# Third layer's products from float16 parts, with breaks in Pool's gathers

## The diff under test

Layer 3's normalised activations are split into a float16 high part and the float16 rest, in the space of layer 2's queries; the weights, times 64, are split likewise into `w3` during four steps of layer 2. Each float32 product becomes three float16 products (high by high, low by high, high by low) added in PSUM. The select bias is multiplied by 64 once, and the component's scale is taken out in ScalarE's copy. The weights' loads are counted with the early ones. Pool waits for each group of four position gathers to land in layer 0 and at the start of layer 2, and for each chunk of returned rows before it issues the next. The number of position gathers changes to 12 + 12 in layer 0, 8 at the start of layer 2, 3 in each of the next eight steps and 2 in the other seven, and the last 58 are issued in layer 3, 3 or 4 after each cell's select product.

```diff
-        LOADS = {..., "early": 4, "later": 5 + (3 if stop > 5 else 0)}
+        LOADS = {..., "early": 8, "later": 1 + (3 if stop > 5 else 0)}
...
             for v in range(EARLY, IN_L0):
                 pool_gather(pool, v)
+                if v % VG == VG - 1:
+                    pool_landed(pool, v // VG)
...
             for c in range(NCH):
-                if c == 3:
-                    pool.wait_ge(s_xg[0], returned(0))
+                if c:
+                    pool.wait_ge(s_xg[(c - 1) % 3], returned(c - 1))
...
-                dve.tensor_tensor(nT[:, cs(c)], nT[:, cs(c)], early, MUL).then_inc(s_norm, 1)
+                if i == 3:
+                    dve_parts3(dve, link, c, nT[:, cs(c)], early)
+                else:
+                    dve.tensor_tensor(nT[:, cs(c)], nT[:, cs(c)], early, MUL).then_inc(s_norm, 1)
...
             for v in range(IN_L0, IN_L1):
+                if v % VG == 0:
+                    pool_landed(pool, v // VG - 1)
                 pool_gather(pool, v)
...
-                    for v in range(IN_L1 + PER_STEP * (b - 1), IN_L1 + PER_STEP * b):
+                    for v in range(IN_L1 + sum(IN_STEP[:b]), IN_L1 + sum(IN_STEP[:b + 1])):
...
-            for v in range(IN_L1 + PER_STEP * (B - 1), S):
-                pool_gather(pool, v)
+            for k in range(NC * NCH // 2):
+                pool.wait_ge(F3["sel"], k + 1)
+                for v in range(IN_L2 + sum(IN_CELL[:k]), IN_L2 + sum(IN_CELL[:k + 1])):
+                    pool_gather(pool, v)
...
+        w3 = wA[:, 6144:8192].bitcast(f16).rearrange("p (r k) -> p r k", r=2)
+        SPLIT = (3, 4, 5, 8)
+        def act_w3(act, j):
+            if j == 0:
+                loaded(act, "early")
+            act.activation(w3[:, 0, cs(j)], l1f_w[:, cs(j)], ACT.Copy, scale=W_UP).then_inc(M0["w_hi"], 1)
+        def dve_w3(dve, j):
+            dve.wait_ge(M0["w_hi"], E + j + 1)
+            dve.scalar_tensor_tensor(w3[:, 1, cs(j)], l1f_w[:, cs(j)], W_UP, w3[:, 0, cs(j)], MUL, SUB).then_inc(M0["w16"], 1)
+        def dve_parts3(dve, link, c, centred, rstd):
+            link(dve.tensor_tensor(early, centred, rstd, MUL))
+            link(dve.tensor_copy(qT[:, c, 0, :], early))
+            dve.tensor_tensor(qT[:, c, 1, :], early, qT[:, c, 0, :], SUB).then_inc(s_norm, 1)
...
-            loaded(te, "later", 5)
+            te.wait_ge(M0["w16"], E + FT)
...
-                        mm = te.matmul(bank(at + r), l1f_w[:, w * D:(w + 1) * D],
-                                       nT[:, cs(2 * (k // NC) + r)], start=True, stop=True)
+                        for i, (a, b) in enumerate(PARTS):
+                            mm = te.matmul(bank(at + r), w3[:, a, w * D:(w + 1) * D], qT[:, 2 * (k // NC) + r, b, :],
+                                           start=(i == 0), stop=(i == 2))
...
-                               bias=col("l1f_comp_b", NC - 1 - k % NC)).then_inc(F3["cand"], 1)
+                               bias=col("l1f_comp_b", NC - 1 - k % NC), scale=1 / W_UP).then_inc(F3["cand"], 1)
...
+            link(dve.tensor_scalar(sel_b[:], sel_bias, W_UP, None, MUL))
...
         EARLY = 12
-        PER_STEP = 3
-        IN_L0 = EARLY + 16
-        IN_L1 = IN_L0 + 6
+        IN_L0 = EARLY + 12
+        IN_L1 = IN_L0 + 8
+        IN_STEP = [0] + [3] * (B // 2) + [2] * (B // 2 - 1)
+        IN_L2 = IN_L1 + sum(IN_STEP)
+        IN_CELL = [4 if k % 5 < 3 else 3 for k in range(NC * NCH // 2)]
+        def pool_landed(pool, g):
+            pool.wait_ge(s_pos[g % 2], 16 * VG * (g // 2 + 1))
```

More of the change, by code:

```diff
@@ L88, in flamingo_kernel @@
         bq = sb("bq", [128, 1])
+        sel_b = sb("sel_b", [128, NC])
         ps = ctx.enter_context(nc.psum_tensor("ps", [128, 8 * 512], f32))
@@ L127, in tok @@
             return slice(b * S, (b + 1) * S)
-        LOADS = {"route": 2, "ctx": 3, "cols": 1, "const": 4, "early": 4, "later": 5 + (3 if stop > 5 else 0)}
+        LOADS = {"route": 2, "ctx": 3, "cols": 1, "const": 4, "early": 8, "later": 1 + (3 if stop > 5 else 0)}
         LOADS.update({"%s%d" % (k, h): 1 for k in ("xrow", "cT") for h in range(2)})
@@ L1052, in act_aside, with dve_aside @@
                 act_queries(act, c)
-        def dve_aside(dve, b):
+        def dve_aside(dve, link, b):
             kind, i, c = aside(b)
@@ L1186, in act_layer2 @@
                 act_aside(act, link, b)
+                if b in SPLIT:
+                    act_w3(act, SPLIT.index(b))
             act_sums(act, link, B - 1)
@@ L1236, in dve_layer2 @@
                 if b:
-                    dve_aside(dve, b - 1)
+                    dve_aside(dve, link, b - 1)
+                if b in SPLIT:
+                    dve_w3(dve, SPLIT.index(b))
         CW2 = 2 * CW
@@ L1357, in dve_layer3 @@
         def dve_layer3(dve, link):
+            sel_bias = wcols[:, COL_AT["l1f_sel_b"][0]:COL_AT["l1f_sel_b"][0] + NC]
+            link(dve.tensor_scalar(sel_b[:], sel_bias, W_UP, None, MUL))
             for k in range(NC * NCH // 2):
@@ L1360, in dve_layer3 @@
                     dve.wait_ge(s_rstd, 2 * NCH)
-                    dve.tensor_tensor(nT[:, cs(NCH - 1)], bank(6), nT[:, cs(NCH - 1)], MUL).then_inc(s_norm, 1)
+                    dve_parts3(dve, link, NCH - 1, bank(6), nT[:, cs(NCH - 1)])
                 if k in (11, 13):
@@ L1365, in dve_layer3 @@
                     dve.tensor_tensor(nT[:, cs(c)], nT[:, cs(c)], early4[c], MUL).then_inc(s_norm, 1)
-                b = col("l1f_sel_b", NC - 1 - k % NC)
+                b = sel_b[:, NC - 1 - k % NC:NC - k % NC]
                 sel = ps[:, CW2 * (k % 2):CW2 * (k % 2 + 1)]
@@ L1505, in pe_layer4 @@
             te.wait_ge(X4["cmblk"], 1)
-            loaded(te, "later", 5)
+            loaded(te, "later", 1)
             te.wait_ge(X4["ones"], 1)
@@ L1800, in flamingo_kernel @@
         xg = big[:, 9 * D + 2 * F:XG_END].bitcast(f16).rearrange("p (r e b k) -> p r e b k", r=2, e=E, b=B)
-        W16_0, LO_0, PAIR_0 = E, 2 * NT, 2 * NT
+        W16_0, LO_0, PAIR_0 = E + FT, 2 * NT, 2 * NT
         gT = pe[0:SW, 2 * E * F:2 * E * F + B * ST * S].rearrange("p (b t s) -> p b t s", b=B, t=ST)
@@ L2539, in _ @@
                     at = (i - 8) // 3 * 512
-                    load("later", l1f_w[:, at:at + 512], "l1f_w", at)
+                    load("early", l1f_w[:, at:at + 512], "l1f_w", at)
             sp.wait_ge(s_x, 2 * NCH)
```

## The computation

```python
# n = layernorm(x), per token; 8 components, 128 outputs
sel  = n @ sel_w.T  + sel_b     # (tokens, 128, 8)
comp = n @ comp_w.T + comp_b    # (tokens, 8, 128)
# per token and output: the component with the largest sel, its comp
x = x + tanh(g_ffn[1]) * comp[argmax(sel)]
```

## Baseline

| what | value |
| --- | --- |
| median of 3 runs | 772.62 us |
| the profiled execution's own time | 773.58 us |
| its span | 771.3 us |
| PE busy | 670.9 us (87%) |
| DVE busy | 557.2 us (72%) |
| ACT busy | 524.1 us (68%) |
| POOL busy | 326.2 us (42%) |
| share of the chain that ended last, PE ps L1294 | 7% |
| share of it, POOL pe L1433 and POOL big L1115 | 3% and 2% |
| L1433 gathers | 128, 1018 ns mean |
| PE, 327 to 336 us | 9.00 us busy of 9.00, granted clock 1.00 |
| DVE, 327 to 336 us | 6.49 us busy of 9.00 |

### Profiler output for the unedited kernel

One profiled execution on the slowest core, in us unless ns is written; L12 is line 12 of the kernel. 1 busy time (PEld: TensorE's weight loads), 2 busy tenths in 40 slices (PEclk: granted clock), 3 DMA queues, 4 the chain that ended last, 5 costly groups with the idle time before them and its releaser, 6 DMA issues.

```text
span 771.3 us, 13536 instructions
## 1 busy us (share of the span) xinstructions
PE 670.9 (87%) x4967; PEld 455.2 (59%) x4975; DVE 557.2 (72%) x1050; ACT 524.1 (68%) x1070; POOL 326.2 (42%) x308
## 2 busy tenths in 40 slices
PE   5388999588599999999799999987999998888967
PEld 5167887233255554544696666646788776666622
DVE  5869995677488846888846788858984256666777
ACT  4775762577477763557626777757886689999877
POOL 4576677777688877770000000169950040000000
PEclk7579998799999999999799999989999999999998
DMA  8426573215211111110000000520000000000001
GB/s 302 151 59 178 136 129 80 52 48 56 42 33 33 32 50 48 49 45 1 1 1 1 1 1 1 196 81 0 2 1 2 0 2 0 1 2 1 0 0 55
DMA packets 24864, 36.10 MB, mean 47 GB/s; under 512 B 5368, under 2 KB 14848, under 8 KB 24800
## 3 DMA queue, kind: packets, MB, share of 16 engines
q1 hardware_dynamic: 18208, 21.73, 9.9%
q0 software_dynamic: 6592, 13.51, 8.1%
HBM read 30.11 MB, written 5.11 MB: 46 GB/s over the span
## 4 chain that ended last, share of the span: by engine, by line
PE 57%; DVE 15%; ACT 13%; issue 6%; POOL 5%; DMA 2%; SPq 0%; ACTq 0%; DVEq 0%; POOLq 0%
PE ps L1294 7%; PE ps L1500 4%; PE ps L1537 3%; PE ps L2006 3%; PE ps L2270 3%; PE ps L1957 3%; POOL pe L1433 3%; POOL big L1115 2%; PE ps L1528 2%; ACT big L2326 2%; PE ps L1518 2%; PE ps L211 2%; PE ps L215 2%; PE ps L767 2%; DVE big L1355 2%
## 5 line engine op out<-in xcount | busy, mean ns | idle before, releaser
L1433 POOL DMA_INDIRECT pe<-in_rpe,idx x128 | 130.3, 1018 | 36.2 <-issue 35.3
L1896 POOL TENSOR_SCALAR big<-big,wcols 128x256 f32<-128x256 f32 x1 | 0.9, 937 | 151.4 <-DMA big<-in_l3f_w 151.4
L382 POOL DMA_INDIRECT pe<-normed_rows,pe x46 | 48.6, 1055 | 25.2 <-issue 10.4
L1294 PE MATMUL ps<-nT,l1f_w 128*128 128x512 f32 x128 | 58.1, 592 | 0.0
L519 ACT ACTIVATE pe<-ps,wcols 128x256 f32<-128x256 f32 x92 | 38.5, 476 | 22.3 <-PE ps L426 22.3
L1640 ACT ACTIVATE big<-ps,small 128x128 f32<-128x128 f32 x128 | 34.8, 383 | 17.4 <-PE ps L1528 17.4
L1177 ACT ACTIVATE big<-ps 128x1024 f32<-128x1024 f32 x32 | 32.7, 1022 | 20.0 <-PE ps L985 20.0
L426 PE MATMUL ps<-big 128*128 128x256 f16 x276 | 37.4, 289 | 5.0 <-DVE big L572 3.8
L1326 ACT ACTIVATE big<-ps,wcols 128x1024 f32<-128x1024 f32 x16 | 17.9, 1116 | 35.0 <-PE ps L1294 35.0
L2270 PEld LDWEIGHTS ps<-big,pe 128*128 128x128 f32 x288 | 34.3, 192 | 11.9 <-ACT big L2318 5.9
L1195 DVE TENSOR_REDUCE small<-ps 128x16 f32<-128x1024 f32 x32 | 38.3, 1218 | 2.9 <-PE ps L979 2.7
(11 more groups left out here) (418 smaller groups left out, 1964.4 us busy)
## 6 DMA issues: line engine op xcount, KB each, us to landing
pe<-in_l2f_w SPq DMA_DIRECT2D x16, 256.0 KB, 6.1
tile_results<-big SPq DMA_DIRECT2D x23, 128.0 KB
pe<-in_xrow SPq DMA_DIRECT2D x4, 512.0 KB, 5.4
big<-in_l0x_w SPq DMA_DIRECT2D x8, 256.0 KB, 6.3
pe<-in_rpe,idx POOLq DMA_INDIRECT x128
cT<-in_cT SPq DMA_DIRECT2D x2, 512.0 KB, 4.5
nT<-in_l0x_w SPq DMA_DIRECT2D x4, 256.0 KB, 6.9
vx<-in_l0x_w SPq DMA_DIRECT2D x4, 256.0 KB, 8.2
```

The lines of the kernel that those rows point to most:

```text
L382: pool.indirect_dma_start(out=xg16[:, i % RX, h, :, :].rearrange("p r n -> p (r n)"), out_offset=None, in_=xrows_d, in_offset=bass.Indirec ...
L1294: mm = te.matmul(bank(at + r), l1f_w[:, w * D:(w + 1) * D], nT[:, cs(2 * (k // NC) + r)], start=True, stop=True)
L1433: pool.indirect_dma_start(out=pe[:, v * D:(v + 1) * D], out_offset=None, in_=ins["rpe"], in_offset=bass.IndirectOffsetOnAxis(ap=idx[:, v:v ...
```

## Timing with the edit

Run time went up by 4.9%.

The changed kernel takes 810.22 us (median of 9 runs), the kernel before 772.11 us (10 runs of the same session); the ratio is 1.0486, 95% interval 1.045 to 1.0522. It is slower by 38 us, on the other side of what was forecast. The profiled execution took 809.07 us, its span is 807.3 us.

A forecast was written before the change was run, and what follows sets the result against it. TensorE was taken to set layer 3's pace, with VectorE taking over after the change. From 772.6 us, 4.5 and 3 came off and 1.5 was added, giving 766.6 us; predicted 766.5, range 759.5 to 772.5.

The forecast's parts named there:

- the step on Pool: Layer 3: Pool's 58 late gathers, 82 us, 84 us to layer 4's large products, leaving 4 to 5 us of 8.
- The step on layer 2: Layer 2, from the ninth step: two gathers a step in place of three, 3 us less in all.
- The breaks: Pool's waits for landed gathers and returned rows, ahead of layer 2: 1.5 us more on the path.
- The twelve float16 products of a cell: Layer 3, TensorE: a cell's twelve float16 products take about 2.6 us, and TensorE needs 3.5 us in all.
- The forecast of 8 us: Layer 3: with VectorE setting the pace at about 4.05 us a cell, its end comes about 8 us earlier.
- The rate of 0.22 us: Layer 3, TensorE: 0.22 us for 512 columns, from six matmuls in 1.31 us with their loads.
- The rival named in the prediction: Breaks stack to 5 us and gathers slowed to 1.5 us hold layer 4 back: 775 us; slower at all 0.11.

## Looking back

### Why the prediction was wrong

**The main cause: the last 58 position gathers were held back until layer 3 began, and then held up the fourth layer.** In the changed kernel Pool stood idle for 25.6 us at the end of layer 2, waiting for the first select product; then it needed 97.6 us for the 58 gathers, and layer 4's large products, which by the chain of waits stand behind the last of them, began 106.8 us after layer 3's first product, against 88.7 us before. With that one wait taken out of the changed kernel the stretch was 76.8 us and the time 779.06 us, 27 us under the changed kernel's 806.4 us on the same base. With the new schedule alone on float32 products the time was 794.4 us against 769.0, and the stretch 102.7 us.

**Where the step on Pool failed.** The prediction did say that Pool takes part of the gain back: 58 gathers at 1.41 us each, 82 us, 2 us behind them, and so 84 us to the large products. Measured were 106.8 us, which are 1.7 us to the first gather, 97.6 us for the 58 and 7.5 us behind the last. Two terms were too small.

The first is the gathers. One took 1.68 us and not 1.41, because VectorE holds Pool up. The two that met VectorE's rows of twelve spreads for layer 4 took 6.56 and 5.82 us and ended 0.1 us behind the twelfth; that is 10.5 us more than two free ones. Without these 10.5 us the rate is 1.50 us; among the rest, gathers that started with a predicated copy took 2.06 us in place of 0.94. The twelve gathers that ran while VectorE stood idle, from 380 to 395 us, took 0.94 or 0.95 us each. The old rate was measured beside a VectorE with gaps, and it could not be carried over to one without.

The second is what stands behind the last gather, 7.5 us and not 2: the rest of its landing (2.51 us, of which 0.94 is the gather's own issue), four turned blocks (1.13), a copy (0.60), and four spreads on ScalarE that stand behind the copy in its order (4.04). The prediction left the spreads out. So it kept 4.5 us of the gain, where 18.1 us were lost.

The Trainium skill, page "SBUF — State Buffer", section "SBUF: two separate sides", says that VectorE and GpSimd share a port pair under an exclusive lock that is held for a whole instruction, and that a VectorE operation in a two-port mode keeps GpSimd from writing the descriptors of its DMAs. The traces here agree that the gather waits: gathers of 0.94 us took 5.82 and 6.56 us beside a row of VectorE operations from SBUF to SBUF. They don't show the mode of these operations, and the wait lasted over all twelve and not over one.

**The step on layer 2 failed in sign.** Forecast were 3 us less, from two gathers a step in place of three; measured were 13.5 us more (119.5 us against 106.1, from a mark early in the layer to the next layer's first product). The chain of the kernel before ran through Pool's gathers and spreads from 216 to 268 us, but TensorE's steps came every 5.8 to 6.0 us while Pool's took 6.6. Pool was living on work done ahead, and its share of the chain was no price per step: TensorE's matmuls waited for one of its spreads only once between 160 and 292 us (us in total, times, longest us).

```profile
PE ps L988 <- POOL big L1115: 1.2, 1, 1.2
```

Fewer gathers could buy little more than these 1.2 us, and the steps with two gathers still came every 5.8 to 6.0 us where nothing else held them up. What cost time is a meeting of two engines: a VectorE operation with its source in SBUF that meets Pool's key and query spreads can last until they are done. The changed kernel's trace, VectorE, then TensorE, then the window from 256 to 270 us with the granted clock third from the end:

```profile
227.94 3.54 DVE L1275 SCALAR_TENSOR_TENSOR big<-l1f_w,big 128x512 f16<-128x512 f32 x1
236.81 0.68 DVE L1275 SCALAR_TENSOR_TENSOR big<-l1f_w,big 128x512 f16<-128x512 f32 x1
255.58 2.01 DVE L1279 CAST nT<-small 128x512 f16<-128x512 f32 x1
```

```profile
232.99 0.33 PE L996 MATMUL ps<-consts,small 128*128 128x128 f32 x1 [3.05 <-DVE small L1213]
260.42 0.48 PE L996 MATMUL ps<-consts,small 128*128 128x128 f32 x1 [3.56 <-DVE small L1213]
```

```profile
256.00:270.00 14.00, 9.90 (x99) 5.30 (x90) 9.18 (x14) 4.92 (x9) 7.21 (x6) 0.63 0.04 11
```

A weight split took 3.54 us where its twins took 0.68, beside two spreads of Pool that ran from 228.01 to 230.92 us. A cast took 2.01 us where it takes 0.43. TensorE then stood still for 3.05 and 3.56 us, and behind the second gap its granted clock fell from the upper level, 2.4 GHz, to the lower, 1.2 GHz (a mean of 0.63 of full speed over 256 to 270 us), and the next step took 9.4 us in place of 6.0. Step by step against the kernel before, the first meeting cost 3.1 us and the second, with the slow step behind it, 7.1 us: 10.2 of the 13.5. Another 1.9 us came near the layer's end, where a normalising operation and its two new part operations stood on the chain; the prediction had put these mostly into Pool's time. What the wait and the clock cost apart is not shown.

With the float16 products alone, Pool's schedule as before, the kernel took 769.5 us, the same as the kernel before: 10.4 us won in layer 3 and lost again in layer 2. With the same work but those operations at another place in VectorE's order, ahead of a reduction and out of the spreads' way, it took 761.8 us, with the clock at 1.00 in both of the stretches compared and the split at 0.68 us. From the same mark to the next layer's first product were 107.2 us there, against 119.7 without the new order and 106.1 in the kernel before. So the loss there is for the most part the meeting and what the clock does behind it, and not the operations' own time. The meeting needs no float16 work either: with the new schedule alone on float32 products a normalising operation that the kernel before has as well took 3.61 us in place of 0.68, and the same stretch took 7.9 us more.

The same section of the Trainium skill names the case: a VectorE operation with two SBUF inputs against a GpSimd operation that reads SBUF, where the one that comes second blocks. The trace agrees for the split and for the normalising product (3.61 us beside spreads of 2.9 us) that one waits for the other's whole instructions; the reductions, which read PSUM, kept their 1.2 us beside spreads. Who comes second can't be read from the recorded starts: the operations of 3.54 and 3.61 us start 0.07 and 0.15 us ahead of Pool's first spread and still waited. The cast that was held up has one input.

**The breaks were under-priced.** Forecast 1.5 us, and by the traces layer 2's first steps came 4.4 us later. VectorE waited 6.24, 5.50 and 4.14 us for the returned rows of the second, third and fourth chunk, where it had waited 2.12, 1.20 and 0.41, since every break moves all chunks behind it, by 1.8 to 1.9 us of idle Pool each. In layer 0 three more breaks took 4.56, 3.02 and 1.78 us, more than four gathers fewer gave back, so that the returned rows' first gather was issued at 124.91 us and not at 122.96. Without the breaks layer 2's first steps came 7.0 us sooner than with them, and the kernel still took 802.6 us against 806.4: they are a side cost, and the timed runs don't resolve it. The 4.4 us are what is left of the 7.0, as there were fewer gathers ahead of the returned rows.

**What held.** The twelve float16 products of a cell cost 2.6 us (1.31 us for a select product), VectorE becomes the limit of the cells, and layer 3 itself gets shorter: with float16 products alone the stretch from its first product to layer 4's was 78.3 us against 88.7. With the order on VectorE changed as well the whole kernel took 761.8 us against 769.0. The forecast of 8 us was, if anything, low, since a cell of VectorE took 3.6 us and not 4.05: its operations overlap by about 0.1 us each at their ends. The rate of 0.22 us for a float16 product of 512 columns held too, though the row it came from was misread: it shows twelve products of 256 columns in 1.31 us, and not six.

**The rival named in the prediction** had the right mechanism (breaks that add up, and gathers slowed by a denser VectorE) and a size of 775 us, 35 us short: it put a gather at 1.5 us where 1.68 was measured, and it named neither a loss in the second layer's steps nor the spreads behind the last landing. It was given a small chance (slower at all: 0.11).

### What to carry to other kernels

Work that an idle engine does ahead of need is a reserve; tying it to a later event spends the reserve, so ask when the last piece will land and what stands behind it in each engine's order, and price the rate beside the neighbours as they will be, not as they were. When an added operation is short, look at what the neighbouring engine does at that moment: another place in the same order was worth 7.7 us here. An engine's share of the chain is no promise that a step gets shorter when the engine gets less to do; compare the step lengths of both engines first, and look for the waits themselves.

### What was not expected of the hardware

A gather on Pool, 0.94 us by itself, lasted as long as an unbroken row of VectorE operations from SBUF to SBUF, 6.56 us at the longest, though each of the twelve is only 0.51 us long (6.16 / 12): it did not get in between them. And a gap in TensorE's work can cost about as much again behind it: after 3.56 us of waiting in the changed kernel its float16 products of 512 columns came 0.42 us apart in place of 0.21 for the next step of layer 2. Not every gap did this: one of 3.05 us, earlier in the same kernel, had no such step behind it, while one of 3.04 us in the kernel with the float16 products alone had. Why is left open.
